# Moving two more scatters of a mixture-of-experts kernel to its second pair of tables

**Profile.** The page is one execution under the profiler, slowest core; times in us unless marked ns, Lnnn a source line. Parts: engine busy times, 40 slices in busy tenths (PEclk is TensorE's granted clock), DMA queues, the critical chain, the costliest instruction groups (busy, mean ns, idle before and its releaser), DMA issues. The chain is left out here.

```text
span 214.1 us, 4008 instructions
## 1 busy us (share of the span) xinstructions
PE 187.1 (87%) x1203; PEld 137.2 (64%) x1203; DVE 148.7 (69%) x448; ACT 96.8 (45%) x287; POOL 145.1 (68%) x129
## 2 busy tenths in 40 slices
PE   7989989588989998999999999998999659989910
PEld 7868879477856555655565556555655339979810
DVE  6767776999534637485674847767546984799993
ACT  2287498293626356344655442655254712222200
POOL 3269769956275868887778887778835754696740
PEclk9999999959999999999999999999999957999975
DMA  5999999998057999999999999999998747999728
GB/s 142 355 357 393 391 417 413 400 278 191 22 139 208 204 255 286 225 240 244 265 274 238 233 273 256 250 224 283 241 233 196 146 49 179 370 395 387 269 108 286
DMA packets 36733, 55.20 MB, mean 258 GB/s; under 512 B 5796, under 2 KB 28006, under 8 KB 36712
## 3 DMA queue, kind: packets, MB, share of 16 engines
q1 hardware_dynamic: 27328, 42.87, 60.1%
q0 software_dynamic: 6144, 9.44, 24.5%
q10 hardware_dynamic: 3240, 2.63, 3.8%
HBM read 37.36 MB, written 17.56 MB: 257 GB/s over the span
## 5 line engine op out<-in xcount | busy, mean ns | idle before, releaser
L591 POOL DMA_INDIRECT expert_sums<-eo,to_row x32 | 53.4, 1667 | 21.1 <-ACT eo L722 13.2
L962 PE MATMUL ps<-gu,gxT 128*64 128x192 f32 x256 | 27.9, 339 | 1.0 <-ACT gxT L700 0.5
L570 POOL DMA_INDIRECT gx<-token_rows,from_row x16 | 16.5, 1033 | 10.3 <-DVEq L1105 5.8
L777 PE MATMUL ps<-wT_hi,xT_hi 128*128 128x256 f32 (+1 forms) x64 | 22.4, 350 | 0.0
L777 PE MATMUL ps<-wT_hi,xT_lo 128*128 128x256 f32 (+1 forms) x64 | 22.3, 349 | 0.0
L777 PE MATMUL ps<-wT_lo,xT_hi 128*128 128x256 f32 (+1 forms) x64 | 22.2, 347 | 0.0
L995 PE MATMUL ps<-dn,hidT 96*64 96x256 f32 x128 | 21.3, 412 | 0.0
L962 PEld LDWEIGHTS ps<-gu,gxT 128*64 128x64 f32 x256 | 15.7, 136 | 7.4 <-issue 4.7
L722 ACT ACTIVATE eo<-ps 128x256 f32<-128x256 f32 x32 | 12.2, 382 | 17.9 <-PE ps L995 15.7
L777 PE MATMUL ps<-bias_hl,ones 128*128 128x256 f32 (+1 forms) x32 | 13.9, 434 | 6.0 <-ACT q L612 4.4
L618 ACT ACTIVATE v<-ps 128x256 f32<-128x256 f32 x16 | 6.2, 384 | 24.8 <-PE ps L777 24.8
(11 more groups left out here) (185 smaller groups left out, 522.5 us busy)
## 6 DMA issues: line engine op xcount, KB each, us to landing
gu<-_L_ffn_gate_up_proj_dram SPq DMA_DIRECT2D x64, 192.0 KB
expert_sums<-zeros SPq DMA_DIRECT2D x10, 640.0 KB, 8.0
dn<-in_L_ffn_down_proj_dram SPq DMA_DIRECT2D x32, 192.0 KB, 4.3
x<-in_L_attn_X_dram SPq DMA_DIRECT2D x4, 512.0 KB, 6.2
token_rows<-q SPq DMA_DIRECT2D x4, 512.0 KB, 6.6
expert_sums<-q SPq DMA_DIRECT2D x4, 512.0 KB, 7.0
wT_hi<-expert_sums SPq DMA_DIRECT2D x8, 256.0 KB, 6.8
wT_lo<-expert_sums SPq DMA_DIRECT2D x8, 256.0 KB, 7.5
```

The lines of the kernel that those rows point to most:

```text
L570: pool.indirect_dma_start(gx_row[i % GX], None, rows[:, :], bass.IndirectOffsetOnAxis(ap=from_row[:, i:i + 1], axis=0)).then_inc(gx_in[i % ...
L591: pool.indirect_dma_start(sums[:, :], bass.IndirectOffsetOnAxis(ap=to_row[:, i:i + 1], axis=0), eo[:, i % 4, :], None, compute_op=ALU.add) ...
L777: mm = pe.matmul(o, a, b, start=(m == 0), stop=(m == len(mms) - 1))
L962: mm = pe.matmul(ps[CAP * e:CAP * e + CAP, B_H, 0:2 * I], gxT[:, i % 2, kd, CAP * e:CAP * e + CAP], gu[:, i % NW, e, kd, :], start=(kd == ...
```

**Starting point.**

- median of 3 runs: 215.99 us (215.43 to 216.16)
- the profiled execution: 216.06 us, span 214.1 us
- TensorE busy: 187.1 us, 87%
- VectorE busy: 148.7 us, 69%
- ScalarE busy: 96.8 us, 45%
- GpSimd busy: 145.1 us, 68%
- HBM traffic: 37.36 MB read, 17.56 MB written

**Task.**

```python
# x: (2, 1024, 256) f32, T = 2048 tokens, h = 256; E = 64 experts, K = 6, CAP = 64, I = 96
scores = softmax(xf @ gate_w.T)
topk_w, topk_idx = top_k(scores, K)
...                       # buf_tok (E, CAP): the tokens of each expert, T where a place is empty
gx = xp[buf_tok]          # (E, CAP, h)
gu = einsum('ech,ehi->eci', gx, gate_up_proj)
g, u = split(gu, 2)
eo = einsum('eci,eih->ech', silu(g) * u, down_proj) * buf_w[..., None]
routed = zeros((T + 1, h)).at[buf_tok.reshape(-1)].add(eo.reshape(-1, h))[:T]
shared = silu(xf @ shared_gate_w.T) * (xf @ shared_up_w.T) @ shared_down_w.T
# result: x + attention(xn) + routed + shared, xn = layernorm(x)
```

**Modification.** One constant goes from 1 to 3. The chain of a pair is 0 if it is even and below `NP - CLOSING`, else 1. Pairs 29 and 31 were on chain 1 already; pair 30 moves from chain 0 to chain 1, so that pairs 29, 30 and 31 all scatter to tables 2 and 3, each after the one before has landed, and chain 0 ends with pair 28. `mixed`, which fills the row numbers for the scatters, follows from the same constant.

```diff
-CLOSING = 1
+CLOSING = 3
```

**Estimate beforehand.** From pair 31 on, VectorE's adds and GpSimd's queue of scatters and half sums set the end. About 0.3 us lost at the start against 0.46 + about 0.4 us won, net about 0.5 us less: 215.5 us, range 213.8 to 218.7.

**Effect.** Change in run time: +5.4%.

The changed kernel took 227.64 us (median of 4 runs, 226.60 to 227.98), the kernel before 215.87 us in the same comparison: ratio 1.0539, interval 1.0499 to 1.0579, so 11.8 us slower. The ratios leave out runs over 1.5% above the fastest of their kernel, and are not exactly the quotients of the medians beside them. The profiled execution took 226.6 us with a span of 224.7 us, against a span of 214.1 us before. Only one scatter changed its tables, that of pair 30, and not two as the title has it: the scatters of pairs 29 and 31 went to tables 2 and 3 before as well. The instructions are the same on every engine but for the split of the small writes of row numbers on VectorE; busy times of the engines hardly tell what happened.

What follows compares the result with a forecast made beforehand.

Steps and rivals of the forecast that it cites:

- From then on all data is in, so GpSimd adds without the second wait, and the stall and most of the stretched add go.: VectorE's second add of a halved part: 0.46 us of waiting for GpSimd and about 0.4 us of stretching would go.
- about 5.5 us while loads run beside it: Landing time of each chained scatter: 29 issued at 170.1, 30 at 175.7, 31 at 181.3, half sums from 183.1 us.
- The rival of the prediction: Scatters 29, 30 share DMA with loads, 7.5 us each; VectorE stalls almost 4 us, 218.9 us; slower by over 0.3%: 0.34.
- is not on the path by itself: First tables' loads start near 173 instead of 176.85 us; that 4 us alone gains nothing, since GpSimd's first half sum moves too.
- at nothing: Second tables' loads slip from 185 to about 187 us, costing nothing, as VectorE needs them only ten microseconds later.

**Why the prediction was wrong.**

**The outcome.** Forecast were 215.5 us, with a range of 213.8 to 218.7; measured 227.6 us against 215.9, 5.4% slower. The main cause is that GpSimd shut VectorE out: its eight adds of table parts came straight behind its last scatter, all with their data in, and VectorE's first add, which reads two operands in SBUF, took 9.01 us instead of 0.69. Three changes let VectorE in, with the scatters as late as in the changed kernel. With a pause behind each GpSimd add that add took 0.69 us and the ratio was 1.029 in place of 1.054; with VectorE's turn enforced, 1.75 us and 1.021. So the lock-out is worth about 5.4 to 7.1 of the 11.8 us (2.5% to 3.3% of 216 us), and somewhat more if these waits cost time of their own. With one short GpSimd operation and a wait between the scatter and the adds, that add took 1.74 us; the four runs, 221.1 to 222.2 us and one of 217.3 beside 217.5 for the kernel before, do not allow a price. Moving only the last scatter of the old kernel behind the loads, with no change of tables, brought the lock-out about as well, 9.02 us, while the same wait behind that scatter gave 1.74 us.

**"From then on all data is in, so GpSimd adds without the second wait, and the stall and most of the stretched add go."** This is the step that failed. It priced adds without waits at a gain of 0.46 + 0.4 us; they cost 8.3 us on one VectorE add. It took GpSimd's waits as pure loss. In the kernel before, GpSimd waited 2.84 us for data between its last scatter and its first add, and 1.86 us before its second; from there the engines took turns, GpSimd's adds 1.7 us apart, VectorE's 0.9 us each. With no wait that held it up behind the scatter GpSimd's adds stood 1.22 us apart, lasted 1.8 us each, and VectorE got no turn until the last was done. It is the wait behind the scatter that counts: with all data in and that wait alone, VectorE was let in after one add. VectorE's stretched second add, 1.77 us, was in the rows of before and was read as a small cost to be won back; it was the sign that one engine waits for the other's whole instruction. The Trainium skill, page "SBUF — State Buffer", sections "Who interferes with whom" and "SBUF: two separate sides", says that a VectorE instruction with two SBUF inputs contends with a GpSimd instruction that reads SBUF, and that whichever starts first has the shared ports for its whole instruction while the other blocks. By that rule the wait would be one GpSimd add; so it was, 1.74 us in all, where each GpSimd add ended before or as the next began. In the changed kernel it was the rest of a whole run of adds, so here the measurement goes beyond the rule.

**The time of a scatter, "about 5.5 us while loads run beside it".** Mis-sized. Measured as the prediction did, from one scatter's start to that of the next, it was 7.7 and 7.9 us; to landing it was 7.0 and 7.2 us beside the loads, and 3.8 us once they were in. With the loads held back the scatters followed each other at 5.2 and 4.6 us. So the last scatter went out at 184.9 us, not 181.3. (The half sums then began 1.0 us behind its start, not 1.8, which gave a little back.) The rival of the prediction, 7.5 us each and a first add almost 4 us late, had this term right (187.8 instead of 184.3 us, 3.5 us) but its 218.9 us lacked the lock-out. At VectorE's first add this is the smaller part of the loss, 3.5 us against 8.3. In the two kernels with a ratio that let VectorE in, by waits that can cost time of their own, 4.6 to 6.2 us were left. The Trainium skill, page "DMA: Bandwidth & Descriptors", section "SWDGE vs HWDGE vs iDMA", says that software-issued and hardware-issued transfers feed different queues inside each DMA engine, between which the engine goes round. That would fit a scatter that shares and does not wait for all loads ahead of it; no trace here shows the order inside an engine.

**The earlier start of the first loads "is not on the path by itself".** Right. They began at 170.1 instead of 176.9 us, and nothing used their data before 185.9, because GpSimd stood between scatters in the queue that holds the half sums: it idled 13.3 us for scatters from 165 us on, where it had idled 0.8 us.

**The later second tables, priced "at nothing".** Held, though their loads slipped further than the forecast 187 us: they began at 188.7 instead of 185.1 us. GpSimd later waited 11.2 us for a part of them, but VectorE, which sets the end, waited for none.

**What came on top.** Shut out, VectorE could not split q for TensorE, which worked 1.41 us in 14 and had a mean granted clock of 0.62 there. After the lock-out VectorE waited 0.28, 0.69 and 0.17 us for tiles. This follows from the lock-out and was not tried apart.

**What to carry to other kernels.**

Serial scatters in an engine's queue delay everything that stands behind them in that queue, so count what follows in it before moving work to a longer chain, and take a scatter's landing time from a stretch with the same DMA traffic as after the change. Where GpSimd and VectorE both work on SBUF operands, a wait of GpSimd behind its last scatter may be what gives VectorE its turns; when a change takes it away, look for one VectorE instruction that lasts as long as a whole run of GpSimd's. A pause of well under a microsecond, a wait for GpSimd's own last operation, gave the turns back here: put behind each of the eight adds it brought the ratio from 1.054 to 1.029.

**What the runs showed of the hardware.**

- One VectorE add was kept waiting for seven GpSimd adds in a row, not for one (9.01 and 9.02 us against 0.69). In four kernels a VectorE add so held up ended about 0.55 us after the GpSimd add that it had waited for: at 196.82 against 196.26, at 203.87 against 203.31, at 190.35 against 189.79, and 198.56 against 198.01 where it waited for one alone.
- Whether that happens hangs on how GpSimd's run begins. Straight behind an indirect DMA the first add lasted 1.84 us with VectorE idle, and the whole run 1.8 us each at a spacing of 1.22; behind a wait that held GpSimd up, the first two lasted 1.25 us at the same spacing. That the overlap of the adds is what keeps the shared access from being released is inferred from these rows; the access itself is in no trace, and spans on GpSimd are rough.
- Which of the two is stretched went by which began first. Where VectorE's add began at 188.67 and GpSimd's at 188.72, VectorE's took 0.69 us and GpSimd's 1.78.
- The scatter of 128 rows with addition landed in 3.8 us with the DMA engines at a busy share of 0.33, and in 7.0 and 7.2 us beside loads, at shares of 0.74 and 1.07.
